# A fused embedding, Mamba scan and routed feed-forward kernel: the last batch's output side laid out anew, two silus merged, one group of small products spread

**Trace summary.** The page is one execution under the profiler, slowest core; times in us unless marked ns, Lnnn a source line. Parts: engine busy times, 40 slices in busy tenths (PEclk is TensorE's granted clock), DMA queues, the critical chain, the costliest instruction groups (busy, mean ns, idle before and its releaser), DMA issues.

```text
span 4520.4 us, 53121 instructions
## 1 busy us (share of the span) xinstructions
PE 3796.4 (84%) x15905; PEld 2165.2 (48%) x15905; DVE 3961.8 (88%) x4728; ACT 2671.4 (59%) x4006; POOL 3605.6 (80%) x3084
## 2 busy tenths in 40 slices
PE   7777668898898888888898988888888987978798
PEld 4444445454444544454454544444444544444444
DVE  2788999999999999999999999999999999989910
ACT  2466656666567666666666665666666665665500
POOL 0577889888898889888898888978888888989800
PEclk9788869999999999999999999999999999999999
DMA  5344335464454545454454545555454544544454
GB/s 176 106 143 141 94 104 169 139 192 147 160 182 160 159 152 170 149 181 150 153 189 148 172 141 181 162 168 161 141 171 144 189 146 150 185 144 152 137 164 148
DMA packets 368176, 702.75 MB, mean 155 GB/s; under 512 B 32289, under 2 KB 138929, under 8 KB 367762
## 3 DMA queue, kind: packets, MB, share of 16 engines
q1 hardware_dynamic: 226160, 434.79, 29.5%
q10 hardware_dynamic: 140194, 260.37, 18.0%
q0 software_dynamic: 1536, 4.20, 0.3%
HBM read 573.13 MB, written 126.10 MB: 155 GB/s over the span
## 4 chain that ended last, share of the span: by engine, by line
DVE 27%; PE 26%; POOL 21%; issue 19%; ACT 5%; DMA 1%; ACTq 0%; DVEq 0%; POOLq 0%; SPq 0%
POOL dBx L664 14%; DVE h_sb L1293 12%; DVE y_acc L1113 8%; PE f_ps L831 7%; PE hT_ps L780 6%; POOL y_acc L584 4%; PE f_ps L867 3%; PE m_ps L932 3%; PE f_ps L760 2%; ACT dA_ps L1642 2%; POOL y_acc L603 2%; ACT y_part L1453 1%; DVE xcg L1124 1%; PE x_ps L957 1%; DVE dt_sb L1131 1%
## 5 line engine op out<-in xcount | busy, mean ns | idle before, releaser
L664 POOL TENSOR_TENSOR dBx<-u_sb,b_row 128x512 f32<-128x512 f32 x2048 | 2562.9, 1274 | 338.0 <-DVE h_sb L1293 335.8
L1293 DVE TENSOR_TENSOR_SCAN h_sb<-dA_ps,dBx 128x512 f32<-128x512 f32 x2048 | 2458.8, 1212 | 153.5 <-ACT dA_ps L1642 81.4
L1642 ACT ACTIVATE dA_ps<-dt_sb,a_sb 128x512 f32<-128x512 f32 x2048 | 1405.2, 689 | 813.8 <-DVE h_sb L1293 785.7
L780 PE MATMUL hT_ps<-ident,h_sb 128*128 128x128 f32 x8192 | 1333.7, 290 | 459.5 <-DVE y_acc L1113 373.6
L780 PEld LDWEIGHTS hT_ps<-ident,h_sb 128*128 128x128 f32 x8192 | 1009.9, 149 | 1467.6 <-DVE y_acc L1113 564.6
L831 PE MATMUL f_ps<-w_ring,y_ring 128*128 128x512 f32 x2048 | 1048.2, 604 | 0.0
L1113 DVE SCALAR_TENSOR_TENSOR y_acc<-hT_ps,c_now,y_acc 128x512 f32<-128x512 f32 x1368 | 993.7, 726 | 52.4 <-PE hT_ps L780 48.7
L584 POOL TENSOR_TENSOR y_acc<-y_acc,y_part 128x512 f32<-128x512 f32 x448 | 571.5, 1276 | 197.3 <-ACT y_part L1453 197.3
L867 PE MATMUL f_ps<-w_ring,h2nT 128*128 128x512 f32 x1024 | 541.8, 621 | 26.7 <-DVE res L1165 26.7
L1453 ACT ACTIVATE y_part<-hT_ps,c_now 128x512 f32<-128x512 f32 x448 | 306.8, 685 | 237.3 <-PE hT_ps L780 235.3
L932 PE MATMUL m_ps<-lowT,m_ring 128*128 128x512 f32 x736 | 388.4, 654 | 47.0 <-DVE cz L1179 32.7
(11 more groups left out here) (173 smaller groups left out, 3064.0 us busy)
## 6 DMA issues: line engine op xcount, KB each, us to landing
b_row<-b_rows ACTq DMA_DIRECT2D x512, 256.0 KB, 3.6
w_ring<-w_o SPq DMA_DIRECT2D x256, 512.0 KB, 3.9
y_ring<-y_spill SPq DMA_DIRECT2D x256, 256.0 KB, 4.6
w_ring<-w_f SPq DMA_DIRECT2D x128, 512.0 KB, 4.1
m_ring<-m_in SPq DMA_DIRECT2D x256, 128.0 KB, 4.3
u_sb<-xc_spill SPq DMA_DIRECT2D x32, 1024.0 KB, 8.1
xcg<-xc_spill SPq DMA_DIRECT2D x32, 1024.0 KB, 8.1
silu_z_spill<-z_st ACTq DMA_DIRECT2D x64, 512.0 KB, 3.0
```

The lines of the kernel that those rows point to most:

```text
L664: nc.gpsimd.tensor_tensor(dBx[:, (4 * S + i) % NX, :], u_sb[:, g % 2, i, :], b_row[:, s % 4, :], ALU.mult) \
L780: mm = nc.tensor.transpose(hT_ps[:, tb % 2, i * P:(i + 1) * P], h_sb[:, (4 * S + i) % NH, tb * P:(tb + 1) * P], ident[:, :])
L1293: nc.vector.tensor_tensor_scan(h_sb[:, (4 * S + i) % NH, :], dA_ps[:, i % 2, :], dBx[:, (4 * S + i) % NX, :], 0.0, ALU.mult, ALU.add).then ...
L1642: nc.scalar.activation(dA_ps[:, i % 2, :], dt_sb[:, g % 2, i, :], ACT.Exp, scale=a_sb[:, 4 * g + i, n:n + 1]).then_inc(exp_done, 1)
```

**Timings so far.**

| what | value |
|---|---|
| time, median of 3 runs | 4527.73 us (4506.81 to 4531.11) |
| the profiled execution | 4522.16 us, its span 4520.4 us |
| VectorE busy | 3961.8 us (88%) |
| TensorE busy | 3796.4 us (84%) |
| GpSimd busy | 3605.6 us (80%) |
| ScalarE busy | 2671.4 us (59%) |

**Task.**

```
h   = sum_c probs[c] * E_in[c][ids] @ W_out[c].T             # embedding, rank 256 in all
x,z = split(layernorm(h) @ in_proj_w)                        # 2048 channels each
xc  = silu(conv4(x) + conv_b)
dt_r, B, C = rmsnorm parts of xc @ x_proj_w.T                # 64, 16, 16 columns
dt  = softplus(dt_r @ dt_proj_w.T + dt_bias)
s_t = exp(dt * A) * s_(t-1) + dt * B_t * xc                  # 2048 channels x 16 states
y   = (sum_n s[n] * C[n] + D * xc) * silu(z)
h   = h + y @ out_proj_w.T                                   # the "O" products
n   = layernorm(h)
out = h + n @ W.T + b + routed low-rank term(n, A, B, gate)  # the "W" products
```

**Modification.** It has four parts. First, while the last batch is scanned, the output side of the batch before it is packed into fewer slots (`BEHIND_LAST`: five O or W products in four slots, where `BEHIND` keeps one in each), and from slot 214 on the first parts of the last batch's own O products (`EARLY_SLOT`: two of the four row blocks, for the three channel groups that have been gated by then) run in the slots so freed. Second, what is left after the last scan is a list in a fixed order (`TAIL`, `tail()`); it uses the banks of the scan as more accumulators, and SBUF of the states as a second set of rows. Third, the last group's y and silu(z) stay in SBUF and do not go through memory. Fourth, in each batch the silus of two z pairs run side by side in slot 71, and the four products of an x tile pair take slots 0, 1, 2 and 4 of a two-step pair, not 0 to 3; some z tiles move by a few slots.

```diff
+    def __init__(self, starts, dense, o_gap, norm, scores, low_rank, added, stats):
+        for tp, h in enumerate(starts):
+            for p in range(72):
+                half, kp, m = p // 36, p % 36 // 4 - 1, p % 4
+                self.put("O", h + int(dense * (p + 2 * half)), (tp, half, kp, m))
+            for p in range(32):
+                half, k, m = p // 16, p % 16 // 4, p % 4
+                self.put("W", h + low_rank[half] - o_gap[half] + int(dense * (p % 16)), (tp, half, k, m))
...
+BEHIND = Behind((0, 124), 1, (16, 16), (76, 83), (92, 95, 97, 99, 99, 105, 128), (104, 122), (109, 126),
+                ((42, 81), (49, 81)))
+BEHIND_LAST = Behind((0, 106), 0.8, (16, 14), (61, 68), (77, 80, 82, 84, 85, 91, 111), (89, 105), (94, 109),
+                     ((36, 66), (36, 66)))
+EARLY_F, EARLY_MX = 214, 236
+for p in range(28):
+    EARLY_SLOT.setdefault(EARLY_F + int(0.8 * p), []).append((0, 0, p // 4 - 1, p % 4))
+    EARLY_SLOT.setdefault(EARLY_MX + int(0.7 * p), []).append((0, 1, p // 4 - 1, p % 4))
+TAIL = ([("O", tp, half, kp) for tp, half in ((0, 0), (0, 1), (1, 0)) for kp in range(6)]
+        + [("O", tp, half, kp) for tp, half in ((0, 0), (0, 1), (1, 0)) for kp in (6, 7)]
+        + [("O", 1, 1, kp) for kp in range(8)]
+        + [("W", tp, half, k) for tp in range(2) for half in range(2) for k in range(4)])
...
-XP_SLOT = {4 * (29 + 2 * q) + m: (q, m) for q in range(8) for m in range(4)}
+XP_SLOT = {4 * (29 + 2 * q) + o: (q, m) for q in range(8) for m, o in enumerate((0, 1, 2, 4))}
-Z_SLOT = {46: 4, 51: 5, 58: 6, 65: 7, 72: 8, 75: 9, 79: 10, 86: 11, 187: 12, 192: 13, 199: 14, 202: 15,
+Z_SLOT = {46: 4, 51: 5, 57: 6, 62: 7, 72: 8, 75: 9, 79: 10, 86: 11, 187: 12, 192: 13, 199: 14, 202: 15,
+Z_LAST = {46: 4, 51: 5, 56: 6, 60: 7, 70: 8, 78: 9, 81: 10, 94: 11, 187: 12, 195: 13, 199: 14, 205: 15}
-A_ZS = {7: 0, 24: 1, 71: 2, 82: 3, 100: 4, 111: 5, 225: 6, 235: 7}
-A_ZS_FIRST = {58: 0, 71: 1, 76: 2, 84: 3, 100: 4, 111: 5, 225: 6, 235: 7}
+A_ZS = {7: (0,), 24: (1,), 71: (2, 3), 100: (4,), 111: (5,), 225: (6,), 235: (7,)}
+A_ZS_FIRST = {58: (0,), 71: (1,), 77: (2,), 84: (3,), 100: (4,), 111: (5,), 225: (6,), 235: (7,)}
...
+        tail_rows_bank = {(0, 0): (f_ps[:, 0, :], f_ps[:, 1, :]), (0, 1): (m_ps[:, :], x_ps[:, :]),
+                          (1, 0): (dA_ps[:, 0, :], dA_ps[:, 1, :]), (1, 1): (hT_ps[:, 0, :], hT_ps[:, 1, :])}
+        tail_turned_bank = (tail_rows_bank[0, 0], tail_rows_bank[1, 1])
+        tail_dense_bank = (tail_rows_bank[0, 0], tail_rows_bank[1, 0])
...
+                        if it.tail:
+                            pool.wait_ge(zsilu_done, 8 * it.b - 1 + i // 2)
+                            nc.gpsimd.tensor_tensor(xcg[:, i, :], xcg[:, i, :], z_st[:, i // 2, k, :], ALU.mult).then_inc(yg_done, 1)
+                            continue
...
+            def tail():
+
+                tail_pairs(1, 0, range(1, 6))
+                for tp, half in ((0, 0), (0, 1), (1, 0)):
+                    tail_pairs(tp, half, (6, 7))
+                tail_pairs(1, 1, range(-1, 4))
+                tail_turn(0)
+                tail_pairs(1, 1, (4, 5))
+                tail_rank(0)
+                tail_pairs(1, 1, (6, 7))
+                for k in range(4):
+                    tail_dense(0, 0, k)
+                tail_mask_turned(0)
+                tail_low_rank(0, 0)
+                tail_dense(0, 1, 0)
+                tail_turn(1)
+                tail_dense(0, 1, 1)
+                tail_dense(0, 1, 2)
+                tail_rank(1)
+                tail_dense(0, 1, 3)
+                tail_low_rank(0, 1)
+                for k in range(4):
+                    tail_dense(1, 0, k)
+                tail_mask_turned(1)
+                tail_low_rank(1, 0)
+                for k in range(4):
+                    tail_dense(1, 1, k)
+                tail_low_rank(1, 1)
...
-            def z_silu(bz, q):
+            def z_silu(bz, pairs):
+                for q in pairs:
...
+                    nc.scalar.activation(z_st[:, q % 2, :, :], z_st[:, q % 2, :, :], ACT.Silu).then_inc(zsilu_done, 1)
                 nc.scalar.preload_act_table_set(EXP_LN_SET)
...
```

More of the change, by code:

```diff
@@ L30 @@
 SLOTS = 4 * STEPS
[L31 to L38, removed]
@@ L39, with put, get, slots @@
-RT_SLOT = {4 * (h + 24) + 3: tp for tp, h in HALVES}
-LR_SLOT = {4 * (h + 26) + 18 * half: (tp, half) for tp, h in HALVES for half in range(2)}
+class Behind:
+    def __init__(self, starts, dense, o_gap, norm, scores, low_rank, added, stats):
+        self.at = {}
+        for tp, h in enumerate(starts):
[5 more added lines that the diff above has]
+                self.put("W", h + low_rank[half] - o_gap[half] + int(dense * (p % 16)), (tp, half, k, m))
+            for half in range(2):
+                self.put("A_O", h + int(dense * (35 + 38 * half)) + 5, (tp, half))
+                self.put("V_S", h + stats[tp][half], (tp, half))
+                self.put("LR", h + low_rank[half], (tp, half))
+                self.put("V_ADD", h + added[half], (tp, half))
+            for j in range(4):
+                self.put("T", h + norm[0] + j, (tp, j))
+                self.put("A_T", h + norm[0] + j + 6, (tp, j))
+            for m in range(8):
+                self.put("FL", h + norm[0] + 4 + m, (tp, m))
+            for kind, slot in zip(("V_M", "A_RS", "P_RS"), (norm[1], norm[1] + 3, norm[1] + 7)):
+                self.put(kind, h + slot, tp)
+            for kind, slot in zip(("A_FL", "V_SC", "A_EXP", "V_CH", "RT", "A_XM", "A_OUT"), scores):
+                self.put(kind, h + slot, tp)
+    def put(self, kind, slot, what):
+        self.at.setdefault((kind, slot), []).append(what)
+    def get(self, kind, slot):
+        return self.at.get((kind, slot), ())
+    def slots(self, kind):
+        return sorted((slot, what) for (k, slot), rows in self.at.items() if k == kind for what in rows)
@@ L42, with tail_count @@
+TAIL = ([("O", tp, half, kp) for tp, half in ((0, 0), (0, 1), (1, 0)) for kp in range(6)]
+        + [("O", tp, half, kp) for tp, half in ((0, 0), (0, 1), (1, 0)) for kp in (6, 7)]
+        + [("O", 1, 1, kp) for kp in range(8)]
+        + [("W", tp, half, k) for tp in range(2) for half in range(2) for k in range(4)])
+TAIL_Y = [at for at, row in enumerate(TAIL) if row[0] == "O" and row[3] < 6]
+def tail_count(kind, at):
+    return sum(row[0] == kind for row in TAIL[:at + 1])
 E1_SLOT, E2_SLOT, E3_SLOT = 6, (10, 13, 16, 19), 28
@@ L69 @@
 A_SP = {slot + 5: gi for slot, gi in D_SLOT.items()}
[L71 to L75, removed]
 V_CONV = A_TAP
@@ L79 @@
 P_E2, P_NORM = V_E2 + 5, A_NORM + 4
-P_RS = {slot + 4: tp for slot, tp in A_RS.items()}
 def dt_in_x(gn, g, i):
@@ L145, in __init__ @@
         self.scan = 0 <= b < nb
-        self.behind = 1 <= b <= nb
+        self.behind = 1 <= b < nb
+        self.last = b == nb - 1
+        self.tail = b == nb
+        self.side = BEHIND_LAST if self.last else BEHIND
         self.ahead = b < nb - 1
@@ L153, in z_tiles @@
         own = {slot: (self.b, tile) for slot, tile in Z_SLOT.items() if tile >= 4} if self.scan else {}
+        if self.last:
+            own = {slot: (self.b, tile) for slot, tile in Z_LAST.items()}
         if self.b == 0:
@@ L169, in fills @@
         if self.behind:
-            rows += [(slot, "m", ("T", b - 1, tp)) for slot, tp in RT_SLOT.items()]
-            rows += [(slot, "x", ("FL", b - 1, tp)) for slot, (tp, m) in FL_SLOT.items() if m == 0]
+            rows += [(slot, "m", ("T", b - 1, tp)) for slot, tp in self.side.slots("RT")]
+            rows += [(slot, "x", ("FL", b - 1, tp)) for slot, (tp, m) in self.side.slots("FL") if m == 0]
+        if self.last:
+            rows += [(EARLY_MX, bank, ("O", b)) for bank in "mx"]
         rows += [(slot, "mx"[z_in_x(tile)], ("Z", bz, tile)) for slot, (bz, tile) in self.z_tiles().items()]
@@ L469, in step @@
                 for slot in range(4 * s, 4 * s + 4):
[L470 to L482, removed]
+                    if it.behind:
+                        for tp, half, kp, m in it.side.get("O", slot):
+                            if m == 0 and kp >= 0:
+                                load_w(bb, 24 * tp + 8 * half + kp, w_o[8 * half + kp])
+                                load_y(bb, tp, half, kp)
+                            elif m == 0 and half == 0:
+                                load_low(bb, tp)
+                        for tp, half, k, m in it.side.get("W", slot):
+                            if m == 0:
+                                load_w(bb, 24 * tp + 16 + 4 * half + k, w_f[4 * half + k])
+                    if it.last:
+                        for tp, half, kp, m in EARLY_SLOT.get(slot, ()):
+                            if m == 0 and kp >= 0:
+                                load_tail(("O", tp, half, kp))
+                            elif m == 0 and half == 0:
+                                load_low(it.b, tp)
                     if it.ahead and slot in X_SLOT:
@@ L511, in step @@
```

(168 more changed lines are left out.)

193 lines of the change are left out of this document (138 added, 55 removed).

**Effect.** New time over old: 0.984, so faster.

The change made the kernel faster by 1.6%: a median of 4448.76 us (4437.85 to 4456.32, 4 runs) against 4518.31 us of the kernel before in the same comparison, a ratio of 0.984 (95% interval 0.9818 to 0.9862). The forecast was a gain of 52 us; the medians differ by 69.6 us.

What follows compares the result with a forecast made beforehand. VectorE was taken to set the pace while a batch is scanned, TensorE alone after the last scan. Terms for the end, the last scan, and silus with x products: 4527.7 - 53 + 14 - 13 = 4476 us, range 4450 to 4504.

Steps and rivals of the forecast that it cites:

- the spread products: Spreading the small x products unloads a crowded slot eight times a batch: about 5 us gained.
- the end: Behind the last scan: 56 products moved into that scan, and waits removed, take 53 us off.
- 4 us of waits: Behind the last scan: added accumulators and the gated y's shorter way save a few us, mostly 3.9 and 3.2 us idle.
- what the last scan gives back: Last batch's scan: moved products make transposes of states now and then late for VectorE, costing 14 us.
- 26 us of slack: Last scan: TensorE had about 75 us idle; 49 us of products go in, leaving some 26 us.
- the price of the merged silus: About seven batches: ScalarE saves one switch from the exponential and back, about 1 us each, some 7 to 10 us.
- a last scan that loses nothing: Favourable case for the last scan, giving back none of the gain; covered by the range of 4450 to 4504 us.

**Why the prediction was wrong, and where it was right.**

**The cause of the measured gain.** The kernel fell from 4518.31 to 4448.76 us for two main reasons. The new output side alone, put into the kernel before, has a ratio of 0.9922, about 35 us (26 to 45 by the interval): 55.3 us less behind the last scan, of which 10.4 us come back in the last scan. The merged silus alone have 0.994, about 27 us. The third part, the spread products, has 0.9983 alone, an interval that just reaches no gain.

**Right: the end.** The forecast was 53 us less behind the last scan: 49 us from 56 products of 0.88 us that run earlier, and 4 us of waits. The stretch went from 221.8 to 166.5 us. Without the early start it was 213.3 us, so the early start is worth 46.8 us of it and the rest of the new order 8.5 us. TensorE is busy in 158.3 of the 166.5 us that are left.

**Right in size, the reason in part: what the last scan gives back.** The forecast was 14 us: the early products would leave TensorE 26 us of slack in the last scan, and so transposes of states would now and then come late for VectorE. The scan grew by 11.7 us, from 488.7 to 500.4 us, and by 15.5 us against the kernel after without packing and early start (484.9 us). Transposes did come late, but the slack did not run out: TensorE stood idle for 84.7 us of the scan before and still for 64.3 us after, as its busy time grew by 32.1 us and not by 49. The agreement in size is in part luck.

By groups of steps, the last eleven, which hold nearly all early products, took 77.53 us against 82.46 us. But VectorE had 6.5 us less work there, because router operations of the batch before had moved forward; its idle time rose from 3.5 to 5.0 us. Steps 44 to 51, where router and low-rank products now fall, grew by 13.6 us; in the kernel after without the packing they took 61.57 us. These steps before and after (start and end, length, then busy time of TensorE, its weight loads, VectorE, ScalarE and GpSimd, then the granted clock, the DMA share and GB/s), and the last eleven before and after:

```profile
4149.76:4209.72 59.96, 53.46 (x237) 29.88 (x235) 58.80 (x70) 35.23 (x59) 58.31 (x49) 0.97 0.47 163
```

```profile
4115.27:4188.85 73.58, 61.16 (x246) 36.98 (x246) 65.30 (x86) 33.49 (x58) 58.02 (x53) 0.84 0.29 89
```
```profile
4216.11:4298.57 82.46, 65.31 (x262) 36.97 (x262) 78.98 (x100) 43.53 (x63) 63.95 (x55) 0.86 0.42 134
```

```profile
4196.29:4273.82 77.53, 69.96 (x286) 38.09 (x286) 72.51 (x80) 42.73 (x60) 62.84 (x51) 0.98 0.60 192
```

Of the 13.6 us, 6.5 are VectorE's own work, as much as left the last eleven steps. The other 7.1 are idle time of VectorE (from 1.2 to 8.3 us), and its longest wait there is in steps 49 and 50:

```profile
4160.03 3.92 PE L901 MATMUL hT_ps<-ident,y_acc 128*128 128x128 f32 x16 [2.89 <-DVE y_acc L1367]
...
4166.44 3.62 PE L996 MATMUL f_ps<-bt_sb,xmT 66*128 66x512 f32 x4
...
4169.85 3.33 PE L1180 MATMUL m_ps<-lowT,m_ring 128*128 128x512 f32 x4
...
4173.65 0.75 DVE L1358 TENSOR_SCALAR y_acc<-hT_ps,c_now 128x512 f32<-128x512 f32 x1 [5.09 <-PE hT_ps L888]
```

TensorE stood 2.89 us for VectorE; its granted clock was 0.50 from 4160.0 to 4166.4 us and 0.56 from there to 4173.6 us. Four low-rank records (3.62 us) and four of a z tile (3.33 us) ran ahead of the transposes for which VectorE waited 5.09 us. Read so, these transposes came late behind seven us of products that TensorE ran at or near half clock after a wait. No run placed these products elsewhere, so this reading of the trace is not tested.

**Wrong: the price of the merged silus.** This is the step that failed. The prediction took VectorE's waits for ScalarE's exponentials, 81.4 us in 84 cases, divided, and gave the silu that goes away 1 us a batch, 7 to 10 us in all. It put nothing on what the silu held up on TensorE. The merge alone measured 27 us (19 to 35 by the interval), and the kernel after shows it in steps 20 and 21 of each of the six batches between the first and the last: 14.19 or 14.20 us each, where the kernel before took 18.60 to 19.02 us. The wait that was used does not hold the cost: it went only from 81.4 to 73.2 us.

The cost sat in the wait of another engine. In the kernel before, the silu of the fourth z pair ran by itself in slot 82. With its two table loads it kept ScalarE for 3.66 us, between two of the copies out of the banks in which TensorE turns the normed rows. TensorE stood 3.79 us for the next copy; its granted clock fell, 0.51 from 2403.4 to 2409.2 us in the batch looked at; four records of a z tile took 3.62 and not 1.88 us; and VectorE waited 2.81 us for the transposes of the states behind them, beside 1.15 us for the exponential. That it is the place and not the number of silus was shown by moving that one silu from slot 82 to 75 in the kernel before, with nothing merged: 4494.46 against 4519.93 us, ratio 0.9946, with the two steps at 14.19 or 14.20 us and the clock at 1.00.

What the saved switches of function add on top is not resolved. The merge alone reached 0.994, 0.0006 more than the move and inside the intervals. In the traces, steps 16 to 19, where the silus run in both, took 1.4 us less a batch with the merge than with the move, so the 1 us that the prediction gave to a switch may hold; what it left out is larger.

The Trainium skill, in "ScalarE: Activation LUTs", What ACT_TABLE_LOAD costs, puts a load at about 1.283 us and a whole switch, with a drain, at about 2.66 us. The trace agrees on the load, 1.28 us; from the first load to the next exponential two loads and a silu of 1.06 us took 3.66 us, so no drain is seen here, and the measurement decides.

**Right within its noise: the spread products.** The forecast was 5 us; alone they gave a ratio of 0.9983 (0.9965 to 1.0001), with 1.1 us less in steps 36 to 43 of a batch.

**The level and the range.** The forecast was counted from a median of 4527.73 us; the comparison's median of the kernel before was 4518.31 us. Of the 27 us between 4476 and 4448.76 us, 9 us are this level, and the 18 us left are about what the silus were mis-sized by (27 us against 7 to 10); the other terms were each off by some 3 us or less. The range's lower end of 4450 us was argued from a last scan that loses nothing, which by the sum gives 4462 us, so only 12 us were left for every other error. Either of the two misses alone would have left the time inside the range.

**What to carry to other kernels.**

Price a piece of work by the stretch in which it runs, not by one kind of wait of the busiest engine: look at which engine stands still right behind it, and follow the waits from there to the pace-setter. Where a helper engine both does a long odd job and empties TensorE's banks, try first to move the job by a few slots; here one number gave 24 us where merging gave 27. When work is packed tighter into a stage, go through it by groups of steps: take off the pace-setter's own work that merely moved, then look at what it waits for and at TensorE's granted clock there. Here the loss was not where the most products are.

**What the hardware showed that was not expected.**

Behind a wait of TensorE for another engine its work was slow as well as late. In the kernel before, a silu with its two table loads held up a copy by ScalarE for which TensorE stood 3.79 us. TensorE's granted clock in the stretch with the held copy, in the one behind it, and in the next (length, busy time of TensorE, weight loads, VectorE, ScalarE and GpSimd, clock, DMA share, GB/s):

```profile
2396.00:2403.40 7.40, 2.74 (x20) 2.05 (x20) 6.25 (x8) 7.13 (x10) 7.40 (x7) 0.92 0.45 165
2403.40:2409.20 5.80, 5.79 (x16) 3.62 (x17) 2.98 (x6) 2.74 (x5) 3.15 (x3) 0.51 0.14 40
2409.20:2414.00 4.80, 3.54 (x34) 3.40 (x33) 4.37 (x5) 2.99 (x7) 3.06 (x5) 1.00 0.24 77
```

After 2.74 busy us of 7.40, TensorE worked for 5.8 us at half clock (1.2 of 2.4 GHz), and it was busy all the time there. Twelve records behind the wait took 5.79 us (1.11, 3.62 and 1.06), and 3.13 us (0.65, 1.88 and 0.60) with the silu moved away: 2.66 us longer, which can account for most of the 2.81 us that VectorE then waited for TensorE; no run tried the clock by itself. The Trainium skill, "TensorE: Matmul & The Clock Gate", What's actually happening, says that a gate sets the array's clock to one of two rates by how busy TensorE has lately been. The trace agrees, with 0.51 behind the 3.79 us wait and 1.00 in the same steps once the wait was gone.

Some of the router's tiny operations on VectorE were slow beside GpSimd's multiplications. In step 46 of the last scan of the kernel after:

```profile
4131.41 4.97 POOL L766 TENSOR_TENSOR dBx<-u_sb,b_row 128x512 f32<-128x512 f32 x4
...
4135.21 1.19 DVE L1450 TENSOR_TENSOR route<-route,gb_sb 128x8 f32<-128x8 f32 x1
4136.31 1.29 POOL L686 TENSOR_TENSOR y_acc<-y_acc,y_part 128x512 f32<-128x512 f32 x1
...
4136.63 0.99 DVE L1453 TENSOR_TENSOR route<-route 128x8 f32<-128x8 f32 x1
```

Eight elements a partition took 1.19 and 0.99 us, and in the kernel after both ended within 0.03 us of the GpSimd operation beside them (4136.38 and 4137.60), while a reduction between them took 0.16 us. In the kernel before, the same two operations, later in its last scan (4229.52 and 4230.94), took 1.19 and 0.99 us as well, so the packing did not cause them. That the two engines got in each other's way is a reading of these rows; no run tried it.
